# Loading the attention bias table once per query block, as overlapping rows of 2,432 elements

**Trace summary.** One profiled execution on the slowest core, in us unless ns is written; L12 is line 12 of the kernel. 1 busy time (PEld: TensorE's weight loads), 2 busy tenths in 40 slices (PEclk: granted clock), 3 DMA queues, 4 the chain that ended last, 5 costly groups with the idle time before them and its releaser, 6 DMA issues. The chain is left out here.

```text
span 4466.4 us, 36094 instructions; the slowest of 8 cores (4351.6 to 4466.4 us)
## 1 busy us (share of the span) xinstructions
PE 2888.9 (65%) x12680; PEld 1205.7 (27%) x12680; DVE 1057.4 (24%) x1900; ACT 1022.2 (23%) x1035; POOL 172.7 (4%) x265
## 2 busy tenths in 40 slices
PE   0246779999953454555455545554464399999997
PEld 0112234444421111111111111111132144444443
DVE  2221012121221222222222222322223231313130
ACT  2300001010113334343334343434311210101010
POOL 0001100000000000000000000000100000000000
PEclk9577899999975666656566666666598599999998
DMA  3279885555524877666666766666710184645454
GB/s 96 30 125 179 172 182 163 169 158 164 161 66 45 89 90 83 96 83 93 83 84 92 87 95 85 90 85 85 80 19 10 38 196 136 193 132 189 136 185 155
DMA packets 333407, 502.24 MB, mean 112 GB/s; under 512 B 62976, under 2 KB 243456, under 8 KB 333072
## 3 DMA queue, kind: packets, MB, share of 16 engines
q1 hardware_dynamic: 181760, 385.97, 39.1%
q0 software_dynamic: 101968, 52.61, 10.0%
q10 hardware_dynamic: 49504, 61.35, 9.4%
HBM read 499.37 MB, written 40.37 MB: 121 GB/s over the span
## 5 line engine op out<-in xcount | busy, mean ns | idle before, releaser
L1035 PE MATMUL at_ppr<-at_pt,at_vtm 128*65 128x512 bf16 x1024 | 430.6, 564 | 632.9 <-DVE at_pt L1107 632.6
L548 PE MATMUL f_p<-hf,f_wgu 128*128 128x512 bf16 x2560 | 603.3, 391 | 122.4 <-DMA f_wgu<-wu_r 87.4
L1086 ACT ACTIVATE at_pexp<-at_ps,at_ngm 128x1024 bf16<-128x1024 f32 x512 | 535.7, 1112 | 397.0 <-PE at_ps L1055 249.4
L625 PE MATMUL f_p<-f_pall,f_wdb 128*128 128x512 bf16 x2560 | 568.8, 385 | 56.2 <-DMA f_wdb<-wd_r 34.9
L559 PE MATMUL f_p<-hf,f_wgu 128*128 128x512 bf16 x2560 | 580.2, 380 | 0.0
L1107 DVE TENSOR_TENSOR at_pt<-at_pexp,at_e 128x1024 bf16<-128x1024 bf16 x512 | 338.2, 686 | 671.5 <-DMA at_e<-etab_scr 486.2
L579 ACT ACTIVATE f_gs<-f_p 128x1024 bf16<-128x1024 f32 x160 | 163.9, 1024 | 1059.2 <-PE f_p L548 1059.2
L548 PEld LDWEIGHTS f_p<-hf,f_wgu 128*128 128x128 bf16 x2560 | 255.3, 100 | 445.0 <-issue 162.3
L1035 PEld LDWEIGHTS at_ppr<-at_pt,at_vtm 128*65 128x65 bf16 x1024 | 120.2, 144 | 866.2 <-issue 847.5
L625 PEld LDWEIGHTS f_p<-f_pall,f_wdb 128*128 128x128 bf16 x2560 | 252.6, 99 | 372.4 <-issue 82.2
L559 PEld LDWEIGHTS f_p<-hf,f_wgu 128*128 128x128 bf16 x2560 | 250.8, 98 | 303.2 <-issue 4.8
(11 more groups left out here) (106 smaller groups left out, 1476.7 us busy)
## 6 DMA issues: line engine op xcount, KB each, us to landing
f_wgu<-wbf_scr SPq DMA_DIRECT2D x140, 1024.0 KB, 6.6
at_e<-etab_scr SPq DMA_DIRECT2D x171, 512.0 KB, 12.8
f_wdb<-wbf_scr SPq DMA_DIRECT2D x140, 512.0 KB, 3.8
at_e<-etab_scr ACTq DMA_DIRECT2D x85, 512.0 KB, 13.2
f_bc<-comb_scr SPq DMA_DIRECT2D x128, 256.0 KB, 6.7
wbf_scr<-f_wgu SPq DMA_DIRECT2D x20, 1024.0 KB, 7.6
wbf_scr<-f_wdb SPq DMA_DIRECT2D x20, 512.0 KB, 4.7
xt<-x ACTq DMA_DIRECT2D x1, 8192.0 KB, 42.3
```

The lines of the kernel that those rows point to most:

```text
L548: pg=pg, tb=tb: h.matmul(pg[:, mc * 512: mc * 512 + 512], wgu[buf][:, c * 256 + mc * 128: c * 256 + mc * 128 + 128], hf[:, c * S + tb * TB ...
L625: mc=mc, po=po, col=col, u=u: h.matmul(po[:, col: col + 512], wdb[buf][:, mc * 1024 + dch * 128: mc * 1024 + dch * 128 + 128], p_all[:, u ...
L1035: par=par: h.matmul(p_pr[0:65, par * 512: par * 512 + 512], vtm[:, c * 65: c * 65 + 65], pt[:, (q % 2) * 2048 + j * 512: (q % 2) * 2048 + ...
L1086: hh=h_: h.activation(out=pexp[:, (q % 2) * 2048 + half_i * 1024: (q % 2) * 2048 + half_i * 1024 + 1024], in_=p_s[:, half_i * 1024: half_i ...
```

**Starting point.**

| what | us |
|---|---|
| three timed runs | 4474.06, 4686.67, 4700.56 (median 4686.67) |
| the profiled execution: its time / span of its slowest core | 4467.91 / 4466.4 |
| VectorE / ScalarE / TensorE busy, whole span | 1057.4 / 1022.2 / 2888.9 |
| first and last multiply by exp(bias), 512 of them | 1447.9, 3207.1 (1759.2 apart) |
| one change of head group, last reciprocal to first multiply | 2558.88 to 2592.67 (33.8) |
| DMA engines busy from 1900 to 3100 us | 67%, 88 GB/s |
| bias loads: SyncE's queue, ScalarE's queue | 171 and 85, of 512 KB, median 12.8 and 13.2 us to landing |

**Reference program.**

```python
scores = einsum('bhqd,bhkd->bhqk', q, k) * scale
scores = scores + bias[rel_idx]          # rel_idx[i, j] = j - i + (s - 1)
weights = softmax(scores)
attn = einsum('bhqk,bhkd->bhqd', weights, v)
```

**Modification.** Bias tiles are now loaded once per block and not once per quad. Key tile c and query t of a block use element 128c + t + p of the block's stretch, so one tile of 128 x 2,432 in which partition p starts at element p holds all 16 key tiles, and key tile c is its columns 128c to 128c + 511. Each row is one run of 4,864 bytes. There are two buffers, one on each of the two queues, where there were three. As the four key tiles of a quad now overlap in the buffer, the multiply is done in four pieces of 512 columns and not two of 1,024; a buffer is given back and the next load issued after the block's last multiply.

```diff
@@ -705,7 +705,7 @@
                 vtm = SB(ctx, "at_vtm", [128, 16 * 65], BF16)
                 pt = SB(ctx, "at_pt", [128, 2 * 2048], BF16)
                 pexp = SB(ctx, "at_pexp", [128, 2 * 2048], BF16)
-                ebuf = [SB(ctx, f"at_e{i}", [128, 4 * 512], F16) for i in range(3)]
+                ebuf = [SB(ctx, f"at_e{i}", [128, 2432], F16) for i in range(2)]
                 win = [SB(ctx, f"at_w{i}", [128, 3 * 1024], BF16) for i in range(2)]
                 wgp = win
                 sigb = SB(ctx, "at_sig", [128, 2 * 512], BF16)
@@ -750,12 +750,11 @@
                 for _g in range(NGRP):
                     for _hl in range(2):
                         for _qg in range(4):
-                            for _q in range(4):
-                                EQ.append((_g * 2 + _hl, _qg, _q))
-                ESEM = ("dea", "deb", "dec")
-                EQUEUE = ("sync", "scalar", "sync")
+                            EQ.append((_g * 2 + _hl, _qg))
+                ESEM = ("dea", "deb")
+                EQUEUE = ("sync", "scalar")
                 e_dma_ev = [None] * len(EQ)
-                e_free_ev = [None] * 3
+                e_free_ev = [None] * 2
                 eq_ptr = [0]
 
                 def issue_next_equad():
@@ -763,20 +762,20 @@
                     if i >= len(EQ):
                         return
                     eq_ptr[0] = i + 1
-                    h_, qg, q = EQ[i]
-                    buf = i % 3
+                    h_, qg = EQ[i]
+                    buf = i % 2
                     qu = EQUEUE[buf]
                     if e_free_ev[buf] is not None:
                         ph.wait(qu, e_free_ev[buf])
                     ph.wait(qu, etab_ready)
                     e_dma_ev[i] = ph.dma(
                         qu, ebuf[buf][:, :],
-                        _ap(etab_d, h_ * TAB + 128 * (q * 4) + 512 * qg,
-                            [(1, 128), (128, 4), (1, 512)]), ESEM[buf])
+                        _ap(etab_d, h_ * TAB + 512 * qg,
+                            [(1, 128), (1, 2432)]), ESEM[buf])
 
                 issue_win(0)
                 issue_win(1)
-                for _ in range(3):
+                for _ in range(2):
                     issue_next_equad()
                 eq_use = [0]
                 ev_attn_done = []
@@ -1096,28 +1095,30 @@
                                     expAB[half_i] = ev_e_
                                     ev_exp[q][half_i] = ev_e_
                                 ei = eq_use[0]
-                                eq_use[0] = ei + 1
-                                ebuf_i = ebuf[ei % 3]
-                                for half_i in range(2):
-                                    ph.wait("vector", ev_exp[q][half_i])
+                                ebuf_i = ebuf[ei % 2]
+                                for j in range(4):
+                                    ph.wait("vector", ev_exp[q][j // 2])
                                     ph.wait("vector", e_dma_ev[ei])
                                     ph.wait("vector", pvlast[q % 2])
-                                    mult_ev[q % 2][half_i] = ph.op(
-                                        "vector", lambda h, q=q, half_i=half_i,
+                                    mev = ph.op(
+                                        "vector", lambda h, q=q, j=j,
                                         ebuf_i=ebuf_i: h.tensor_tensor(
-                                            out=pt[:, (q % 2) * 2048 +
-                                                   half_i * 1024:
-                                                   (q % 2) * 2048 +
-                                                   half_i * 1024 + 1024],
+                                            out=pt[:, (q % 2) * 2048 + j * 512:
+                                                   (q % 2) * 2048 + j * 512
+                                                   + 512],
                                             in0=pexp[:, (q % 2) * 2048 +
-                                                     half_i * 1024:
+                                                     j * 512:
                                                      (q % 2) * 2048 +
-                                                     half_i * 1024 + 1024],
-                                            in1=ebuf_i[:, half_i * 1024:
-                                                       half_i * 1024 + 1024],
+                                                     j * 512 + 512],
+                                            in1=ebuf_i[:, q * 512 + j * 128:
+                                                       q * 512 + j * 128 + 512],
                                             op=ALU.mult), inc="v")
-                                e_free_ev[ei % 3] = mult_ev[q % 2][1]
-                                issue_next_equad()
+                                    if j % 2 == 1:
+                                        mult_ev[q % 2][j // 2] = mev
+                                if q == 3:
+                                    eq_use[0] = ei + 1
+                                    e_free_ev[ei % 2] = mult_ev[q % 2][1]
+                                    issue_next_equad()
                             emit_pv(3)
                             flush_b()
                             ph.wait("scalar", ev_pv[3])
```

**Forecast.** Transfers were taken to bound attention, with the reciprocals' round trip setting the block. Blocks falling from 23.8 to 16.5 us save 467 us of 4,474, giving 4,007, taken as 4,020 us for trips still meeting a load; range 3,890 to 4,240.

**Outcome.** Change in run time: -15.7%.

The changed kernel takes 3,759 to 3,780 us where the kernel before takes 4,465 to 4,480 us: a ratio of 0.8434, with a 95% interval of 0.8404 to 0.8463.

The account below looks back on a forecast made before the run.

Parts of the forecast that it names:

- the round trip of the reciprocals: Attention: a block is no shorter than its reciprocals' trip through DRAM, 19.4 us, and waits for the bias fall inside it.
- the trip would fall to about 8.2 us: Reciprocals' store and load back in attention: with less bias traffic, an estimated 8.2 us, scaled as 3.3 to 7.8.
- the trip then fits behind three quads: Attention block: the shortened trip of 8.2 us is hidden by the three quads that follow a reciprocal.
- the bias load would no longer be waited for: VectorE's multiply in attention: one load of 623 KB has a whole block to land, so the 486.2 us wait goes.
- compute then sets a block at 16.5 us: Attention block after the change: four P·V groups 3.38 us apart, 13.5 us, plus about 3 us, where it was 23.8.
- the start and end of a block 3 us: Attention block: an estimated 3 us added to the 13.5 us of its four quads.
- changes of group: Attention: seven changes of head group at 33.8 us each, taken off the 1759.2 us stage before dividing by 64 blocks.
- the prediction had 467: Whole attention: 64 blocks, each shortened from 23.8 to 16.5 us, save 467 us of 4,474 us.
- priced at some tenths of a microsecond: VectorE's multiply, each split in two: some tenths of a microsecond more a quad, for which VectorE has room.
- The strongest way to the other side: Reciprocals' store queues behind large packets, trip stays near 20 us: about 4,460 us; chance of a time within 2% 0.05.

**Why the prediction was right in direction and mechanism, and too small in size.**

The main cause is the number of bytes of bias that attention reads, 608 KB a block (the prediction's 623, in KB of 1,000 bytes) in place of 2,048. With the rows overlapped within a quad only, so that 896 KB a block were read in the old four loads and three buffers, and the multiply in four pieces, the kernel took 3,879 to 3,914 us instead of 4,468. With the changed kernel's bytes cut into 2,048 packets a block, as many as before the change, it took 3,802 to 3,806 us. So neither the lead of a block nor the length of the packets is by itself needed for most of the gain; no run went without both.

That the round trip of the reciprocals (stored to DRAM, read back as a broadcast row, and then awaited by VectorE) sets a block's length and hides the waits for the bias: right in the kernel as it stood. With the multiply waiting for no bias load, and the loads still running, nothing was gained (4,570 us, a single time), and the waits for the trip rose from 525 to 1,071 us. But the bias came close behind: with the trip waited for one block later the kernel took 4,294 to 4,327 us, and the waits for the bias rose from 486 to 670 us. The two waits were two faces of the same traffic, and taking one away mostly lengthened the other.

That the trip would fall to about 8.2 us once the traffic is less: right, in part by luck, as the prediction shortened all of it in one proportion, that of the broadcast load's best 3.3 us to its median of 7.8. It went from 19.4 to 7.9 us in the blocks compared, the store of 2 KB from a median of 11.3 us to landing to 2.1, its load back from 8.0 to 4.5 us: the store shrank far more than the load. That the trip then fits behind three quads held only roughly, since three of the faster quads last 7.0 us: 128.3 us of waits for it are left. The bias was loaded from the queues of SyncE and ScalarE, the trip ran on GpSimd's, and still the trip was slowed. The Trainium skill says why that can be, in "DMA: Bandwidth & Descriptors", section "Issuing engines are not separate DMA queues": DMAs of all issuing engines run on the same 16 DMA engines. The trace agrees, with the two medians of the store.

That the bias load would no longer be waited for: right, 486.2 us became none.

That compute then sets a block at 16.5 us: this is the term that failed. The quad (four key tiles) was priced at 3.38 us, the distance of two groups of P·V matmuls that had all their data; four quads made 13.5 us and the start and end of a block 3 us. Measured, two quads of exponentials start 4.68 us apart (1907.10 to 1911.78), 2.34 us a quad, and an undisturbed block takes 10.98 us. Over the stage it is (1072.1 - 7 x 41.3)/64 = 12.2 us, with 41.3 us for one change of head group (1955.15 to 1996.46). The start and end of a block then have 12.2 - 4 x 2.34 = 2.8 us, close to the 3 us that was estimated, though the average also holds what is left of the waits for the trip; in the undisturbed block they have 1.6 us. The sum with the measured terms is 64 x (23.8 - 12.2) = 742 us, less 7 x 7.5 us for changes of group that grew from 33.8 to 41.3 us and that the prediction left as they were: 690 us, where the prediction had 467.

The price of a quad was read at TensorE's lower clock, and the prediction has no term for the clock. The two quads that were priced, in the kernel before, and one block of the changed kernel (window and length, busy us of TensorE's matmuls and weight loads, VectorE, ScalarE and GpSimd, then granted clock, DMA share, GB/s):

```profile
2414.20:2421.20 7.00, 6.43 (x22) 2.01 (x20) 2.69 (x6) 4.56 (x5) 0.55 (x1) 0.52 0.81 87
...
1910.25:1921.23 10.98, 7.42 (x37) 2.59 (x36) 6.88 (x18) 8.73 (x10) 1.08 (x2) 1.00 0.38 71
```

A granted clock of 0.52 is almost all at the lower of the two levels, 1.2 GHz, and 1.00 is the upper, 2.4 GHz. At the lower one TensorE is the engine that fills the time (6.43 of 7.00 us), at the upper one ScalarE (8.73 of 10.98, TensorE 7.42). The two priced groups had no wait directly in front of them, but VectorE had just waited for transfers, 4.77 us before 2407.99 and 3.64 us before 2412.92. A score matmul of 512 columns takes 0.58 to 0.61 us in the stretch that was read and 0.37 to 0.39 us in the changed kernel, the P·V group 1.92 and 1.05 us. The Trainium skill describes this in "TensorE: Matmul & The Clock Gate", section "What's actually happening": the clock is gated by how busy the engine has lately been. The granted clocks agree: over 1 ms of attention (1450 to 2450 us) the clock was 0.64 with TensorE busy for 515 us before the change, and 0.82 with 710 us after it, at shorter matmuls.

Busy time over a long stretch does not tell the clock, though. With the multiply waiting for no bias load and the loads still running, the clock in that stretch was 0.70 with TensorE busy for only 432 us, as VectorE's waits for transfers then came once a block (64 in all); and nothing was gained, because the round trip still set the block.

The warning stood in the trace of before, one quad after the two that were priced (timeline of TensorE there, 2400 to 2438 us):

```profile
2421.52 1.20 PE L1035 MATMUL at_ppr<-at_pt,at_vtm 128*65 128x512 bf16 x4 [0.51 <-DVE at_pt L1107]
...
2426.89 1.89 PE L1035 MATMUL at_ppr<-at_pt,at_vtm 128*65 128x512 bf16 x4 [4.17 <-DVE at_pt L1107]
```

After a few dense quads the same four matmuls took 1.20 us; the next wait for a bias load was followed by 1.89 us again. So the change took away the waits and also brought a faster clock for what was left. Four pieces for the multiply, priced at some tenths of a microsecond, cost 0.76 us for two pieces where one of 1,024 columns took 0.69, hidden as assumed (VectorE is busy for 6.88 us of the block).

The strongest way to the other side was that the small store queues behind large packets and the trip stays near 20 us, for about 4,460 us. It did not happen: with rows of 4,864 bytes the store landed in 2.1 us. Predicted were 4,020 us, no less than 3,890; the runs lie at 3,759 to 3,780.

What stays open: why the old bias loads left a core at no more than 86 to 113 GB/s in attention. All eight cores read at the same time, and no run here used fewer; but that alone cannot be the reason, as the same core moved 153 GB/s in the FFN ahead of the attention (300 to 1370 us of the kernel before), with its DMA engines 63% busy where they were 69% busy in attention. The share of the gain that is the clock's alone was not isolated either, as no run held the clock while it removed the waits.

**What to carry to other kernels.**

When an engine waits in turn for several transfers, look for the traffic that slows them all: removing one of the waits saved 0 to 175 us here, both 380 to 400 us, and more than halving the bytes 554 to 589 us. Where a tile is Toeplitz (each row is the row above it, shifted by one element), load it once as overlapping rows and let the slices overlap in SBUF. And price compute after the waits at the clock that a fed engine gets: look for the shortest instance of the same instruction in the trace, not for one that follows soon after a wait.

**What the runs showed of the hardware that was not expected.**

Neither the length of the packets nor how busy the engines are told by itself what a DMA engine moved. Queues of SyncE (q1) and ScalarE (q10): the changed kernel from 1450 to 2450 us, and the kernel before in its FFN from 300 to 1370 us (packets, MB, share of 16 engines):

```profile
q10 hardware_dynamic: 6416, 25.40, 9.3%
q1 hardware_dynamic: 4176, 18.06, 6.4%
...
q1 hardware_dynamic: 40816, 137.90, 43.8%
```

From 1450 to 2450 us the kernel before moved 78.47 MB on the two queues in 61.4% of 16 x 1000 us, 8.0 GB/s an engine, in packets of about 1 KB. With the changed kernel's bytes in packets of 304 bytes it was 42.39 MB in 20.7%, 12.8 GB/s, and with its rows of 4,864 bytes 43.46 MB in 15.7%, 17.3 GB/s. So shorter packets than before went faster. Nor was it load alone: in the FFN, with the engines 63% busy where they were 69% busy in attention, SyncE's queue moved 18.4 GB/s an engine, in packets of 3.4 KB on average. What made the old bias loads slow is not shown; that all packets of a block come from the same 5 KB of DRAM was not varied.

The Trainium skill gives 512 bytes as the least transfer for line rate, in "DMA: Bandwidth & Descriptors", section "Specifications". Packets of 304 bytes do use more engine time here than long rows for nearly the same bytes (20.7% against 15.7%), but packets of 608 bytes use nearly as much (19.4%), the engines had room, and the kernel lost about 1%.

A transfer of 2 KB can take nearly as long as one of 512 KB. In the kernel with the old loads running, no bias load waited for in the multiply and the trip waited for one block later, the store of the reciprocals landed after a median of 13.3 us, beside 15.6 us for a bias load of 512 KB.
